# Two layers on one core: the second layer's FFN taken out of the fixed slots

**Profile.** The page is one execution under the profiler, slowest core; times in us unless marked ns, Lnnn a source line. Parts: engine busy times, 40 slices in busy tenths (PEclk is TensorE's granted clock), DMA queues, the critical chain, the costliest instruction groups (busy, mean ns, idle before and its releaser), DMA issues.

```text
span 1850.3 us, 30740 instructions
## 1 busy us (share of the span) xinstructions
PE 1437.3 (78%) x9750; PEld 1048.4 (57%) x9750; DVE 1206.0 (65%) x3809; ACT 881.2 (48%) x2662; POOL 902.0 (49%) x1320
## 2 busy tenths in 40 slices
PE   5888869997788678898889467765899876657665
PEld 3656558885554446676666345533677664434443
DVE  2333321002435975578889588999876899999994
ACT  4676734443675435545545254532545443334431
POOL 4666651224664664444445555545444455444442
PEclk9898979998888769999999788876999996877687
DMA  6000047872000303453342100004265410000000
GB/s 208 10 18 10 18 148 267 274 263 93 20 15 9 120 30 120 137 195 117 128 153 68 50 1 12 3 9 134 86 225 182 152 61 6 12 11 3 9 3 5
DMA packets 56932, 156.61 MB, mean 85 GB/s; under 512 B 14946, under 2 KB 36052, under 8 KB 43604
## 3 DMA queue, kind: packets, MB, share of 16 engines
q1 hardware_dynamic: 53700, 147.30, 24.0%
q0 software_dynamic: 3072, 7.34, 1.3%
HBM read 140.20 MB, written 14.42 MB: 84 GB/s over the span
## 4 chain that ended last, share of the span: by engine, by line
PE 33%; DVE 31%; POOL 13%; issue 10%; ACT 7%; POOLq 4%; DVEq 2%; DMA 1%; ACTq 0%
DVE rest L1132 14%; PE mb L785 10%; PE mb L792 8%; DVE tops L1140 8%; POOL etile L977 6%; PE sc L640 5%; POOL rden L984 3%; PE tb L649 2%; DVE tops L1113 2%; POOLq L985 2%; PE mb L766 2%; PE mb L693 2%; DVE tops L1114 2%; POOL w L1045 1%; PE mb L746 1%
## 5 line engine op out<-in xcount | busy, mean ns | idle before, releaser
L994 POOL TENSOR_TENSOR etile<-etile,rest 128x375 f32<-128x375 f32 x224 | 215.1, 982 | 347.4 <-DVE rest L1132 346.5
L977 POOL TENSOR_TENSOR etile<-etile,rden 128x375 f32<-128x375 f32 x448 | 356.0, 816 | 40.4 <-issue 11.8
L1132 DVE MATCH_REPLACE8 rest<-tops,rest 128x375 f32<-128x375 f32 x672 | 354.6, 532 | 0.8 <-issue 0.8
L649 PE MATMUL tb<-ident,etile 128*125 128x128 f32 x1344 | 271.3, 325 | 99.0 <-POOL etile L977 95.8
L649 PEld LDWEIGHTS tb<-ident,etile 128*125 128x125 f32 x1344 | 212.1, 215 | 222.3 <-issue 202.2
L1140 DVE MAX8 tops<-rest 128x8 f32<-128x375 f32 x672 | 332.8, 536 | 0.0
L849 ACT ACTIVATE pT<-tb 125x384 f32<-125x384 f32 x448 | 217.0, 500 | 187.5 <-PE tb L649 185.9
L1110 DVE TENSOR_REDUCE top<-sc 128x2 f32<-128x750 f32 x112 | 104.5, 934 | 256.5 <-PE sc L640 256.1
L785 PE MATMUL mb<-xT,w 128*128 128x128 f32 x1600 | 197.1, 283 | 18.9 <-DVE X L1185 10.7
L785 PEld LDWEIGHTS mb<-xT,w 128*128 128x128 f32 x1600 | 193.0, 199 | 25.2 <-DVE X L1185 11.9
L829 ACT ACTIVATE etile<-sc,negm 128x375 f32<-128x375 f32 x224 | 128.8, 575 | 158.1 <-POOL negm L972 158.0
(11 more groups left out here) (173 smaller groups left out, 2100.0 us busy)
## 6 DMA issues: line engine op xcount, KB each, us to landing
w<-in_w SPq DMA_DIRECT2D x100, 1024.0 KB, 5.0
ctxT<-in_ctxT SPq DMA_DIRECT2D x32, 375.0 KB, 3.0
b<-in_b SPq DMA_DIRECT2D x50, 128.0 KB, 4.3
xrow<-tile_rows SPq DMA_DIRECT2D x50, 128.0 KB, 4.4
tile_out<-yrow SPq DMA_DIRECT2D x50, 128.0 KB, 5.0
tile_rows<-w SPq DMA_DIRECT2D x3, 768.0 KB, 13.4
out_x<-out_row SPq DMA_DIRECT2D x16, 112.0 KB, 1.9
X<-in_x SPq DMA_DIRECT2D x1, 1680.0 KB, 10.5
```

Of the source, the lines that this page charges most:

```text
L649: mm = pe.transpose(tb[k][0:KCH, t * P:(t + 1) * P], etile[layer][g % RING][:, t * KCH:(t + 1) * KCH], ident[:])
L977: pool.tensor_tensor(e[:], e[:], rden[layer][:, s:s + 1].broadcast_to([P, KEYS]), ALU.mult)\
L994: pool.tensor_tensor(e[:], e[:], rest[(g + i) % RESTS][:], ALU.subtract)
L1132: ins = dve.match_replace(z[:], top[:, 8 * r:8 * r + 8], z[:] if r else e[:], 0.0)
```

**Old kernel.**

- time, median of three runs: 1849.94 us (1848.25 to 1855.5)
- profiled execution: 1852.09 us, span 1850.3 us
- TensorE (PE) busy: 1437.3 us, 78%
- VectorE (DVE) busy: 1206.0 us, 65%
- ScalarE (ACT) busy: 881.2 us, 48%
- GpSimd (POOL) busy: 902.0 us, 49%
- chain that ended last: PE 33%, DVE 31%, POOL 13%, issue 10%
- granted TensorE clock, mean: 0.863

**Computes.**

```python
x = x + tanh(g_xattn[0]) * xattn0(layernorm(x), ctx)     # 16 heads of 16, full softmax
x = x + tanh(g_ffn[0])   * ffn0(layernorm(x))            # 8 experts, top 2, 256 -> 1024 -> 256, ReLU
x = x + tanh(g_xattn[1]) * xattn1(layernorm(x), ctx)     # softmax over the 32 largest scores only
x = x + tanh(g_ffn[1])   * ffn1(layernorm(x))            # 16 experts of 64, top 4 by sigmoid, ReLU
```

**Patch.** The FFN of layer one leaves `PLAN` and becomes a lane, `FFN`, of nine steps per batch, in order of the batches. `program()` gives one lane step to a step of the program when the running estimate of TensorE's work is under VectorE's plus `BIASF`, when layer one has no slots left, or when the lane has as many steps left as layer one has slots, less `MARGIN`. A batch's lane may begin after slot 6 of the next batch. The bias for expert units goes from 30 to 45. `RANK` of layer zero goes from slot 13 to slot 2 of the next batch, and the gate of a group's dispatch goes with it. The dispatch's scatters and the return's gathers and additions go by single batches, the additions two behind the gathers, where they went in three parts; the rest after the dispatch is 3 steps for 6. A step that would hold nothing is left out unless events are due or layer one waits.

```diff
--- before.py
+++ after.py
@@ -67,34 +67,36 @@
 FIRST_ONLY = ("BO", "BOX")
 PREP = ("K0", "LN1Q", "LN2Q", "XQ", "Q0")
 OWN = ("K1", "Q1", "V01", "V2", "PV0", "XB")
-LATE = ("HWT0", "HWT1", "VAL")
 EARLY = {5: ("PV1",), 12: ("PV0",)}
+RANKED, NORMED = 2, 8
 PLAN = (
-    {0: ("Q1",), 1: ("K1",), 2: ("XB",), 4: ("LN1Q",), 5: ("LN2Q",), 6: ("O", "V01"), 7: ("LN1F", "V2", "XQ"),
-     8: ("LN2F",), 9: ("XN",), 10: ("GATE",), 11: ("K0",), 12: ("GATE2", "Q0"), 13: ("RANK", "BO", "BOX")},
-    {0: ("Q1", "HWT0"), 1: ("HWT1", "K1"), 2: ("XB", "VAL"), 6: ("O", "V01"), 7: ("LN1F", "V2"), 8: ("LN2F",),
-     9: ("XN", "LN1Q"), 10: ("KEYS0", "SEL", "LN2Q"), 11: ("KEYS1", "K0", "XQ"), 12: ("PICK", "Q0"),
-     13: ("BO", "BOX")},
+    {0: ("Q1",), RANKED: ("RANK",), 1: ("K1",), 3: ("XB",), 4: ("LN1Q",), 5: ("LN2Q",), 6: ("O", "V01"), 7: ("LN1F", "V2", "XQ"),
+     8: ("LN2F",), 9: ("XN",), 10: ("GATE",), 11: ("K0",), 12: ("GATE2", "Q0"), 13: ("BO", "BOX")},
+    {0: ("Q1",), 1: ("K1",), 2: ("XB",), 6: ("O", "V01"), 7: ("V2",), 9: ("LN1Q",), 10: ("LN2Q",), 11: ("K0", "XQ"),
+     12: ("Q0",), 13: ("BO", "BOX")},
 )
+
+FFN = (("LN1F",), ("LN2F",), ("XN",), ("KEYS0", "SEL"), ("KEYS1",), ("PICK",), (), ("HWT0", "HWT1"), ("VAL",))
 
 PREP_SLOTS = ((4, 5, 7, 11, 12, 13), (9, 10, 11, 12, 13))
 NO_BANK = ("LN1Q", "LN2Q", "LN1F", "LN2F", "GATE2", "PICK", "XB", "BASE0", "PUT", "ROWS", "GET", "ADD")
-PUTS = 3
-REST_B, REST_R, REST_A = 1, 6, 0
+REST_B, REST_R = 1, 3
 
 TENSOR = {"Q1": 7, "Q0": 7, "K0": 14, "K1": 14, "V01": 20, "V2": 10, "PV0": 14, "PV1": 14, "O": 10, "XN": 4, "XQ": 4,
           "GATE": 5, "RANK": 11, "KEYS0": 19, "KEYS1": 19, "SEL": 4, "HWT0": 6, "HWT1": 6, "VAL": 37}
 VECTOR = {"O": 4, "LN1Q": 9, "LN2Q": 4, "LN1F": 9, "LN2F": 4, "PICK": 15, "VAL": 5, "GATE": 10, "GATE2": 8, "RANK": 3}
 UNIT, DENSE = 38, 2
-BIAS, BIAS0, FORGET = 30, 30, 300
+BIAS, BIAS0, BIASF, FORGET = 45, 30, 20, 300
+MARGIN = 20
 HOLD = 12, 0
 
 
 class Step:
 
 
-    def __init__(self, one=None, zero=None, experts=(), events=()):
+    def __init__(self, one=None, zero=None, ffn=None, experts=(), events=()):
         self.at = (zero, one)
+        self.ffn = ffn
         self.experts, self.events = tuple(experts), tuple(events)
 
     def slot(self, layer):
@@ -119,12 +121,12 @@
         n = self.at[layer][0]
         if stage in FIRST_ONLY:
             return n == -1
+        if stage == "RANK":
+            return n >= 2
         if stage in PREP:
             return n < BATCH - 1
         if stage in OWN:
             return 0 <= n < BATCH
-        if stage in LATE:
-            return n >= 2
         return 1 <= n <= BATCH
 
     def todo(self, early):
@@ -135,7 +137,10 @@
                 n, slot = self.at[layer]
                 for stage in (EARLY if early else PLAN[layer]).get(slot, ()):
                     if self.has(layer, stage):
-                        out.append((layer, stage, n))
+                        out.append((layer, stage, n - 1 if stage == "RANK" else n))
+        if not early and self.ffn is not None:
+            b, k = self.ffn
+            out += [(1, stage, b + (2 if stage == "VAL" else 1)) for stage in FFN[k]]
         if not early:
             out += [(None, stage, t) for stage, t in self.experts + self.events]
         return out
@@ -158,12 +163,6 @@
     for i, t in enumerate(tiles):
         yield [("U0", t), ("U1", t)] + [("R", s) for s in tiles[i + 1:i + 2]]
         yield [("D", t)]
-
-
-def part_of(g, part):
-
-    first = [FIRST[g] + SIZES[g] * i // PUTS for i in range(PUTS + 1)]
-    return range(first[part], first[part + 1])
 
 
 def slots_of(layer):
@@ -172,8 +171,8 @@
     for n in range(BATCH):
         for slot in range(SLOTS):
             yield n, slot
-    for n in range(BATCH, BATCH + (1, 2)[layer]):
-        for slot in range(SLOTS if n == BATCH else 3):
+    for n in range(BATCH, BATCH + 2 - layer):
+        for slot in range(7 if layer else SLOTS if n == BATCH else RANKED + 1):
             yield n, slot
 
 
@@ -190,17 +189,18 @@
 
     def gated(self):
 
-        return not self.slots or self.slots[0] > (FIRST[self.g + 1], SLOTS - 1)
+        return not self.slots or self.slots[0] > (FIRST[self.g + 1] + 1, RANKED)
 
     def events(self):
 
         if self.stage == "attend" and self.g < len(SIZES) and self.gated():
-            self.waiting = [("BASE0", self.g)] + [None] * REST_B + [("BASE", self.g)] + [("PUT", (self.g, i)) for i in range(PUTS)] \
+            self.waiting = [("BASE0", self.g)] + [None] * REST_B + [("BASE", self.g)] + [("PUT", (self.g, i)) for i in range(SIZES[self.g])] \
                 + [("ROWS", self.g)] + [None] * REST_R
             self.stage = "dispatch"
         if self.stage == "experts" and not self.units:
-            self.waiting = [("GET", (self.g, i)) for i in range(PUTS)] + [None] * REST_A \
-                + [("ADD", (self.g, i)) for i in range(PUTS)]
+            size = SIZES[self.g]
+            self.waiting = [(stage, (self.g, i - ago)) for i in range(size + 2) for stage, ago in (("GET", 0), ("ADD", 2))
+                            if 0 <= i - ago < size]
             self.stage = "return"
         if not self.waiting:
             return []
@@ -231,7 +231,7 @@
 
 def due_now(back, n, slot):
 
-    if n + 1 >= BATCH or slot < 8 and n >= 0:
+    if n + 1 >= BATCH or slot < NORMED and n >= 0:
         return True
     return max(g for g in range(len(SIZES)) if FIRST[g] <= n + 1) <= back.done
 
@@ -239,34 +239,43 @@
 def program():
 
     back, one = Background(), list(slots_of(1))
+    ffn = [(b, k) for b in range(BATCH) for k in range(len(FFN))]
     tensor = vector = 0
-    while one or back.left():
+    while one or ffn or back.left():
         count = 2 if not one or one[0][0] >= 0 else 1
         due = bool(one) and due_now(back, *one[min(count, len(one)) - 1])
         if due and one[0][0] < 0 and back.slots and back.slots[0] <= HOLD:
             due = False
-        mine = [one.pop(0) for _ in range(min(count, len(one)))] if due else [None] * count
+        mine = [one.pop(0) if due and one else None for _ in range(count)]
         if not due:
             tensor = vector = 0
-            for first in mine:
-                zero = back.slot()
-                unit = [stage for _ in range(DENSE) for stage in back.unit()]
-                yield Step(None, zero, unit, back.events())
-            continue
         for first in mine:
             tensor, vector = tensor + Step(first).tensor(1), vector + Step(first).vector(1)
         more = 0
         while more < min(len(mine), len(back.units)) and tensor < vector + BIAS:
             more, tensor = more + 1, tensor + UNIT
-        beside = count == 1 or tensor < vector + BIAS0
+        beside = not due or count == 1 or tensor < vector + BIAS0
         for i, first in enumerate(mine):
             zero = back.slot() if beside else None
-            if zero:
+            if zero and due:
                 work = Step(None, zero)
                 tensor, vector = tensor + work.tensor(0), vector + work.vector(0)
-            if i >= more and back.units and tensor < vector + BIAS:
-                more, tensor = i + 1, tensor + UNIT
-            yield Step(first, zero, back.unit() if i < more else (), back.events())
+            unit = []
+            if not due:
+                unit = [stage for _ in range(DENSE) for stage in back.unit()]
+            elif i < more:
+                unit = back.unit()
+            elif back.units and tensor < vector + BIAS:
+                unit, tensor = back.unit(), tensor + UNIT
+            at = one[0] if one else (BATCH, SLOTS)
+            third = None
+            if ffn and (ffn[0][0] + 1, 6) < at:
+                if tensor < vector + BIASF or not one or len(ffn) >= len(one) - MARGIN:
+                    third = ffn.pop(0)
+                    work = Step(ffn=third)
+                    tensor, vector = tensor + work.tensor(1), vector + work.vector(1)
+            if first or zero or third or unit or back.stage in ("dispatch", "return") or not due:
+                yield Step(first, zero, third, unit, back.events())
         tensor, vector = max(tensor, vector - FORGET), max(vector, tensor - FORGET)
 
 
@@ -484,7 +493,7 @@
         w2_landed = [sem(f"w2_landed{k}") for k in both]
         xrow_landed = [sem(f"xrow_landed{k}") for k in both]
         y_stored = [sem(f"y_stored{k}") for k in both]
-        mix_landed = [sem(f"mix_landed{i}") for i in range(PUTS)]
+        mix_landed = [sem(f"mix_landed{i}") for i in range(GROUP)]
         mix_added = sem("mix_added")
 
         block = ctx.enter_context(nc.Block())
@@ -649,13 +658,13 @@
                     mm = pe.transpose(tb[k][0:KCH, t * P:(t + 1) * P],
                                       etile[layer][g % RING][:, t * KCH:(t + 1) * KCH], ident[:])
                 mm.then_inc(t_filled[k], 1)
-                t_turns.at[layer] = k, before + 1
-
-            def weighted(layer, c, m, k):
```

(15 more changed lines are left out.)

**Forecast.** From about 600 us the second layer's top-32 selection on VectorE was taken to set the pace, so only its idle time could go. Terms -50 + 10 - 10 - 5 + 5 = -50 us gave 1800 us, between 1745 and 1850.

**Outcome.** Run time stayed within half a per cent, down by 0.38%.

The kernel went from 1850.74 us to 1844.3 us (medians of 20 runs each): 0.9962 of the time before, 95% interval 0.9944 to 0.998, 6.4 us less. The profiled execution after has a span of 1838.1 us, the one before 1850.3 us, so the traces show 12.2 us where the medians show 6.4; the traces are used for where, the ratios for how much.

The account below looks back on a forecast made before the run.

Parts of the forecast that it names:

- the term that carried the forecast, the lane's: Experts' stretches, 600 to 1500 us: sliding the FFN out of steps where TensorE is behind cuts VectorE's waits, about 50 us gained.
- the smaller terms: Beside the lane's 50 us: catching up 10 us lost, ranks 10 gained, events and shorter rests 5 gained, later gate 5 lost.
- About 50 us of the 128 us can go: VectorE waits 127.9 us for scores, 600 to 1500 us; five to six batches' FFN, 9 us each, leave expert stretches.
- TensorE's share of 68 of 100: Closing stretch: TensorE busy 68 of 100 us, VectorE 97; the FFN was to slide into later steps where TensorE has slack.
- Perhaps 10 us back: The margin rule forces the lane to catch up by about batch 12, one lane step a slot: perhaps 10 us lost.
- VectorE's work is the same before and after: From about 600 us to the end: VectorE's work is unchanged, so time can only fall by its idle time there.
- The ranks, 20.2 us of TensorE's waiting, half of it for VectorE: RANK three slots after its mask: TensorE's 20.2 us wait before it, 600 to 1500 us, goes; 10 us gained.
- Ranks, gate and events were forecast at 10 us together: Ranks 10 us gained, events by batches and shorter rests some 5 us gained, later gate some 5 us lost.
- The later gate, 5 us lost: The gate of a group comes three slots later: some 5 us lost.
- The strongest case for slower: Lane shifts work only a batch or two, bias 45 puts experts before scores, later gate idles TensorE: about 1870 us; slower 0.15.

**Why the forecast had the direction and not the size.**

The main cause of the measured outcome is that the change is two changes of opposite sign. The ranks, the gate and the events, taken alone, brought the kernel to 0.9919 of the time before (0.9889 to 0.9948); the lane and its bias, taken alone, to 1.0163 (1.0123 to 1.0203); both together to 0.9962. With the first part and the bias of 45 but no lane the kernel came to 0.9887 (0.9843 to 0.993), so beside the first part the lane costs 0.75%, some 14 us. The traces, which show 8.0 of these 14 us, say how. Over layer one's sixteen batches the ranks, the gate and the events took VectorE's idle time from 203.7 to 180.5 us. The lane, at the same bias, took it from 175.4 to 172.8 us only, and VectorE's own work rose from 1032.0 to 1042.7 us.

The forecast was 1800 us, from 1745 to 1850; the time, 1844.3 us, lies inside the range, but the forecast gain was 50 us and the measured one 6.4. That the direction was right is luck: the term that carried the forecast, the lane's, had the wrong sign, and the smaller terms made up for it.

**"About 50 us of the 128 us can go" because the FFN slides out of the expert stretches.** This is the step that failed: of VectorE's idle time the lane took 2.6 us, as above, and without the first part the lane and its bias added 12.4 us to it (216.1 for 203.7). The FFN did leave batches 2 to 4, but expert units took its room there (71 expert stages, entries of expert units, in batches 1 to 4 for 65 without the lane at the same bias, counted in the list of steps that `program()` gives out). The prediction also read TensorE's share of 68 of 100 as room for the FFN in the closing stretch; when the lane was let run in every slot of batches 11 to 13, by a margin of 0, batches 12 to 15 took 263.1 us instead of 246.8 and the kernel 1856.0 us.

**"Perhaps 10 us back" for the forced catching up.** Batches 8 to 11 hold 49 lane steps where 36 are their own. They took 321.0 us; without the lane they took 314.6 us at a bias of 30 and 324.8 us at the bias of the change, 45. So the runs show no such loss for the lane there, and taking the margin away cost more than it gave.

**"VectorE's work is the same before and after."** This is the second step that failed, and it set the lane's sign in the traces. The instructions are the same, the busy time is not: 1217.6 us for 1206.0, mostly since some small instructions of the FFN's top-four step now run beside GpSimd's work. With that step allowed at even slots only, where it stood before, the busy time was 1208.6 us, but that also held the lane back, VectorE stood 31.3 us more in the sixteen batches than in the change, and the kernel took 1853.69 us. So no run takes the longer instructions away alone.

**The ranks, 20.2 us of TensorE's waiting, half of it for VectorE.** The wait went, but that its going made the gain is not shown. With the ranks and their gate moved and nothing else, batches 0 to 7 took 664.4 us for 684.4. Yet 18.0 of the 20.2 us had stood in batches 5 to 7, which took 259.5 us for 259.4 with 8 expert stages in them instead of 4, and the gain is in batches 0 and 1 (172.3 us for 193.6), where the later gate leaves 9 expert stages of 16. With the lane alone and the ranks in their old place the wait fell to 3.0 us, and the kernel was slower. The 20 us were not kept to the end (1849.5 us in all) until the events went by batches with shorter rests, which took another 10.4 us from batches 0 to 7 and spared the third group's return a wait of 12.4 us; together 0.9919. Ranks, gate and events were forecast at 10 us together and came to 15 (0.81% of 1850). (The ranks moved by three slots and now stand four, not three, behind the mask.)

**The later gate, 5 us lost.** Layer one started 4.6 us later (572.2 for 567.6), but in eight kernels whose steps up to there are the same it started anywhere from 564.7 to 574.9 us, so this loss can be neither confirmed nor refused. The prediction left out that the later gate also takes expert work out of layer one's first two batches, which is where the kernel gained.

**The strongest case for slower: a larger bias puts expert units ahead of the scores.** The bias alone did no harm (0.9887 with it, 0.9919 without, intervals overlapping). The lane did, and in other arrangements through VectorE's idle time as well. With the lane never put off and every FFN step in its old slot VectorE worked 1028.1 us and stood 209.5 us in the sixteen batches, and the kernel came to 1.0072 of the time before: expert units were chosen before the lane's work was counted. Counted first, it came to 1.0017 (the intervals just overlapping), still 1.3% behind the kernel without the lane. Of that, in batches 0 to 4, where the steps of the two hold the same, only the FFN's later place inside the steps differs, and they took 413.7 us for 402.0. And where layer one stands for a group's return the lane runs on, and VectorE waited 11.8 and 12.2 us for a norm from GpSimd. Which instructions in that order matter, and how much of this holds in the change as made, where the lane is put off, stays open.

**What to carry to other kernels.**

Take a change of several parts apart before crediting the part that gave it its name: here the side part made more than the whole gain, and the headline cost half of it. When engines work through one program in order, a low busy share is not room: where the contents of every step were the same, the FFN's later place inside the steps went with 11.7 us in five batches. A planner that counts work must count all of it before it chooses what stands beside it. And a wait that goes is not yet the cause of a gain: look whether the time was gained where the wait had stood.

**What the hardware showed that was not expected.**

Some of VectorE's small instructions take longer beside GpSimd's wide ones. The closing stretch after, VectorE around one top-four step (start, duration in us):

```profile
1657.97 0.25 DVE L1233 RECIPROCAL prob<-sexp 112x16 f32<-112x16 f32 x1
1658.30 0.18 DVE L1235 MAX8 ptop<-prob 112x8 f32<-112x16 f32 x1
...
1659.54 0.25 DVE L1243 TENSOR_TENSOR selw<-prob,prest 112x16 f32<-112x16 f32 x1
...
1659.95 0.62 DVE L1246 TENSOR_SCALAR selw<-selw,psum 112x16 f32<-112x16 f32 x1
```

GpSimd in the same microseconds:

```profile
1658.95 1.58 POOL L988 TENSOR_TENSOR etile<-etile,rden 128x375 f32<-128x375 f32 x2
1660.64 1.90 POOL L1034 TENSOR_TENSOR hid<-hid,selw 112x1024 f32<-112x1024 f32 x1
```

The last multiply of 112x16 took 0.62 us and ended at 1660.57, when GpSimd's pair of instructions (1658.95 + 1.58 = 1660.53) had ended; before the change, with GpSimd idle, the same one took 0.23 us:

```profile
1620.92 0.23 DVE L1235 TENSOR_SCALAR selw<-selw,psum 112x16 f32<-112x16 f32 x1
```

Over all sixteen batches that multiply took 450 ns in the mean after and 234 ns before; with the three others of the step that grew it makes 9.1 of the 11.6 us by which VectorE is busy longer. The maximum and the reciprocal took the same 0.18 and 0.25 us both times. The Trainium skill's page "SBUF — State Buffer", section "Who interferes with whom", says that `tensor_scalar` may take a port pair that VectorE shares with GpSimd, and that whichever comes second waits for the other's whole instruction; the trace agrees, 0.62 us for 0.23, with its end at the end of GpSimd's pair.
